# Node update of a message-passing network: copies of transposed features and sums moved ahead in the engines' orders

## The edit

The per-group loops of three engines are unrolled into fixed orders. ScalarE copies the transposed features of the first two groups ahead of the first sigmoid, and later ones ahead of the tanh, or of the sigmoid, of an earlier group. TensorE transposes one group, at two places two groups, ahead of the products. VectorE does the sums of up to three groups ahead of the states. The operations themselves, their sizes, buffers and waits stay.

```diff
--- before.py
+++ after.py
@@ -70,7 +70,7 @@
 LO_CH = 13
 PICK_ROWS = BATCHES + 2
 SLOT_FILL = ZERO // (TB * P // D) * (TB * P // D)
-assert BATCHES * TB == TILES and ITERS * 2 == BATCHES and ITERS > CH
+assert GROUPS == 7 and BATCHES * TB == TILES and ITERS * 2 == BATCHES and ITERS > CH
 
 
 def chunks(g):
@@ -580,14 +580,38 @@
                     .then_inc(mht_ready, 1)
 
             def gates_out(rounds, steps):
-                for g in range(GROUPS):
-                    transposed(g, rounds)
+
+                def sigmoid(g):
                     act.wait_ge(node_made, rounds * GROUPS + (g + 1))
                     gp = node_ps[g % 2][:, :].rearrange("p (c f) -> p c f", f=4 * D)
                     nc.scalar.activation(gates[:, chunks(g), :], gp[:, 0:group_size(g), 0:2 * D], ACT.Sigmoid)\
                         .then_inc(rz_ready, 1)
+
+                def tanh(g):
                     act.wait_ge(pre_ready, steps * GROUPS + (g + 1))
                     nc.scalar.activation(cand2[:, chunks(g), :], cand[:, chunks(g), :], ACT.Tanh).then_inc(n_ready, 1)
+
+                transposed(0, rounds)
+                transposed(1, rounds)
+                sigmoid(0)
+                transposed(2, rounds)
+                tanh(0)
+                sigmoid(1)
+                tanh(1)
+                sigmoid(2)
+                transposed(3, rounds)
+                tanh(2)
+                sigmoid(3)
+                transposed(4, rounds)
+                tanh(3)
+                sigmoid(4)
+                transposed(5, rounds)
+                tanh(4)
+                transposed(6, rounds)
+                sigmoid(5)
+                tanh(5)
+                sigmoid(6)
+                tanh(6)
 
             first_features(0)
 
@@ -940,30 +964,45 @@
                     stage(1 - u, bass.ds(batch * NPE, NPE), bass.ds(batch * ROWS, ROWS))
 
             def update(rounds, steps, loaded, base, parts=True):
-                for g in range(GROUPS + 1):
-                    if g < GROUPS:
-
-                        k = group_size(g)
-                        dve.wait_ge(agg_in[g], loaded(k))
-                        a = agg[:, chunks(g), :]
-                        link(nc.vector.tensor_tensor(a, a, conv_sb[:, :].unsqueeze(1).broadcast_to([P, k, D]),
-                                                     ALU.add), base)
-                        nc.vector.tensor_scalar_max(mh[:, chunks(g), 0:D], a, 0.0).then_inc(m_ready, 1)
-                    if g > 0:
-
-                        q = g - 1
-                        k = group_size(q)
-                        c1, c2 = cand[:, chunks(q), :], cand2[:, chunks(q), :]
-                        dve.wait_ge(rz_ready, steps * GROUPS + (q + 1))
-                        gp = node_ps[q % 2][:, :].rearrange("p (c f) -> p c f", f=4 * D)
-                        link(nc.vector.tensor_tensor(c1, gates[:, chunks(q), 0:D], gp[:, 0:k, 3 * D:4 * D],
-                                                     ALU.mult), base)
-                        nc.vector.tensor_tensor(c1, c1, gp[:, 0:k, 2 * D:3 * D], ALU.add).then_inc(pre_ready, 1)
-
-                        dve.wait_ge(n_ready, steps * GROUPS + (q + 1))
-                        link(nc.vector.tensor_tensor(c1, mh[:, chunks(q), D:2 * D], c2, ALU.subtract), base)
-                        link(nc.vector.tensor_tensor(c1, c1, gates[:, chunks(q), D:2 * D], ALU.mult), base)
-                        nc.vector.tensor_tensor(mh[:, chunks(q), D:2 * D], c1, c2, ALU.add).then_inc(h_ready, 1)
+
+                def sums(g):
+
+                    k = group_size(g)
+                    dve.wait_ge(agg_in[g], loaded(k))
+                    a = agg[:, chunks(g), :]
+                    link(nc.vector.tensor_tensor(a, a, conv_sb[:, :].unsqueeze(1).broadcast_to([P, k, D]),
+                                                 ALU.add), base)
+                    nc.vector.tensor_scalar_max(mh[:, chunks(g), 0:D], a, 0.0).then_inc(m_ready, 1)
+
+                def state(q):
+
+                    k = group_size(q)
+                    c1, c2 = cand[:, chunks(q), :], cand2[:, chunks(q), :]
+                    dve.wait_ge(rz_ready, steps * GROUPS + (q + 1))
+                    gp = node_ps[q % 2][:, :].rearrange("p (c f) -> p c f", f=4 * D)
+                    link(nc.vector.tensor_tensor(c1, gates[:, chunks(q), 0:D], gp[:, 0:k, 3 * D:4 * D],
+                                                 ALU.mult), base)
+                    nc.vector.tensor_tensor(c1, c1, gp[:, 0:k, 2 * D:3 * D], ALU.add).then_inc(pre_ready, 1)
+
+                    dve.wait_ge(n_ready, steps * GROUPS + (q + 1))
+                    link(nc.vector.tensor_tensor(c1, mh[:, chunks(q), D:2 * D], c2, ALU.subtract), base)
+                    link(nc.vector.tensor_tensor(c1, c1, gates[:, chunks(q), D:2 * D], ALU.mult), base)
+                    nc.vector.tensor_tensor(mh[:, chunks(q), D:2 * D], c1, c2, ALU.add).then_inc(h_ready, 1)
+
+                sums(0)
+                sums(1)
+                sums(2)
+                state(0)
+                sums(3)
+                state(1)
+                state(2)
+                sums(4)
+                state(3)
+                sums(5)
+                sums(6)
+                state(4)
+                state(5)
+                state(6)
                 if parts:
                     dve.wait_ge(h_ready, rounds * GROUPS + GROUPS)
                     split(base)
@@ -1138,12 +1177,30 @@
                     products(g, rounds * GROUPS, w_lin_sb)
 
             def gate_products(rounds, steps):
-                for g in range(GROUPS):
+
+                def features(g):
                     transposes(g, rounds * GROUPS, rounds * GROUPS + (g + 1))
+
+                def gate(g):
                     if g >= 2:
 
                         pe.wait_ge(pre_ready, steps * GROUPS + (g - 1))
                     products(g, rounds * GROUPS, w_gru_sb)
+
+                features(0)
+                features(1)
+                gate(0)
+                features(2)
+                gate(1)
+                gate(2)
+                features(3)
+                gate(3)
+                features(4)
+                gate(4)
+                features(5)
+                features(6)
+                gate(5)
+                gate(6)
 
 
             pe.wait_ge(dst_ready, 1)
```

## The program it belongs to

```python
h = relu(layernorm(x))                      # 3125 nodes, 32 features
out = h = relu(h @ lin0_w.T + lin0_b)
eh = relu(e_feat @ en1_w.T + en1_b)         # 103125 edges, 128 hidden
w_e = (eh @ en2_w.T + en2_b).reshape(-1, 32, 32)
for _ in range(6):                          # STEPS
    msg = einsum('ei,eio->eo', out[src], w_e)
    agg = segment_sum(msg, dst, 3125) + conv_bias
    m = relu(agg)
    # GRU cell
    r = sigmoid(ir + hr); z = sigmoid(iz + hz)   # from m @ wih.T + bih, h @ whh.T + bhh
    n = tanh(inn + r * hn)
    out = h = (1.0 - z) * n + z * h
return x + out
```

## The kernel as it stood

| | before |
|---|---|
| time, median of 3 runs | 4702.75 us (4698.92 to 4707.15) |
| profiled execution, its own time | 4699.82 us |
| span of its trace | 4698.0 us |
| TensorE busy | 4413.8 us, 94% |
| VectorE busy | 3602.5 us, 77% |
| ScalarE busy | 1928.6 us, 41% |
| GpSimd busy | 3458.6 us, 74% |
| chain that ended last, by engine | POOL 39%, PE 32%, issue 19%, DVE 4%, DMA 4% |
| granted TensorE clock, 4640 to 4659 us and 4659 to 4665 us | 1.00 and 1.00 |
| granted TensorE clock, 4665 to 4686 us (most of the last update) | 0.53 |

### Its profile

How to read it: one execution, slowest core, us unless ns; L and a number is a source line. 1 busy time by engine, 2 the same in 40 slices (tenths; PEclk the granted TensorE clock), 3 DMA queues, 4 the chain that set the end, 5 groups by cost and what they waited for, 6 DMA issues and landing times.

```text
span 4698.0 us, 118998 instructions
## 1 busy us (share of the span) xinstructions
PE 4413.8 (94%) x40243; PEld 3947.1 (84%) x40243; DVE 3602.5 (77%) x5931; ACT 1928.6 (41%) x4489; POOL 3458.6 (74%) x3573
## 2 busy tenths in 40 slices
PE   7999999699999989999979999988999997999997
PEld 6999999588888878888868888877888886888886
DVE  8777776487887767887768787867888886888786
ACT  3555555243444334444424444433444443444443
POOL 5777777477777767777767777776777776777776
PEclk8999999799999989999979999988999998999998
DMA  4444444244444334444424343433444443444443
GB/s 109 116 116 117 116 123 116 71 109 109 117 111 109 98 83 110 117 109 116 110 71 110 109 116 109 111 89 95 115 109 109 116 111 73 118 109 109 109 112 80
DMA packets 339907, 500.51 MB, mean 107 GB/s; under 512 B 135898, under 2 KB 289308, under 8 KB 339880
## 3 DMA queue, kind: packets, MB, share of 16 engines
q1 hardware_dynamic: 189566, 436.55, 30.7%
q0 software_dynamic: 113920, 58.55, 8.8%
q10 hardware_dynamic: 36394, 5.07, 0.7%
HBM read 437.75 MB, written 62.13 MB: 106 GB/s over the span
## 4 chain that ended last, share of the span: by engine, by line
POOL 39%; PE 32%; issue 19%; DVE 4%; DMA 4%; ACT 1%; POOLq 1%; DVEq 0%; ACTq 0%
POOL xg L486 39%; PE g_ps L1202 14%; PE cand_ps L1186 5%; PE eh_ps L1168 4%; PE slot_bank L1236 3%; DMA xg<-node_table,idx_now 3%; PE slot_bank L1219 3%; PE cand_ps L1120 1%; PE eh_ps L1186 1%; DVE xm L872 1%; PE slot_bank L1246 0%; POOL agg L500 0%; ACT mh_t L579 0%; PE slot_bank L1239 0%; POOLq L478 0%
## 5 line engine op out<-in xcount | busy, mean ns | idle before, releaser
L486 POOL DMA_INDIRECT xg<-node_table,idx_now x3410 | 3309.3, 970 | 1140.7 <-issue 1119.7
L1202 PE MATMUL g_ps<-xm,eh 128*128 128x224 f32 x9672 | 2226.1, 367 | 66.9 <-DVE xm L872 66.8
L627 ACT COPY g_sb<-g_ps 128x448 f32<-128x448 f32 (+1 forms) x2604 | 1335.7, 526 | 1593.5 <-PE g_ps L1202 1586.8
L1202 PEld LDWEIGHTS g_ps<-xm,eh 128*128 128x128 f32 x9672 | 1766.4, 194 | 233.2 <-issue 102.2
L872 DVE TENSOR_TENSOR xm<-xg,mask_bank 128x1344 f32<-128x1344 f32 x744 | 1240.2, 1667 | 299.1 <-DMA xg<-node_table,idx_now 289.0
L1186 PE MATMUL cand_ps<-h_parts,pick 128*128 128x416 f32 (+1 forms) x3224 | 839.2, 387 | 16.4 <-DVE pick L849 14.3
L891 DVE TENSOR_TENSOR kept<-cand_ps,chunk_mask 128x416 f32<-128x416 f32 x806 | 468.4, 588 | 427.0 <-PE cand_ps L1186 408.3
L896 DVE TENSOR_REDUCE xg<-kept 128x64 f32<-128x832 f32 (+1 forms) x744 | 732.2, 984 | 25.5
L1186 PEld LDWEIGHTS cand_ps<-h_parts,pick 128*128 128x128 f32 x3224 | 604.2, 196 | 28.7 <-DVE h_parts L838 14.5
L1186 PE MATMUL eh_ps<-h_parts,pick 128*128 128x416 f32 (+1 forms) x2480 | 560.1, 368 | 22.8 <-DVE h_parts L838 22.8
L1236 PE MATMUL slot_bank<-g_sb,w_sb 128*32 128x182 f32 x11904 | 497.5, 319 | 3.1 <-ACT g_sb L627 3.1
(11 more groups left out here) (142 smaller groups left out, 1684.6 us busy)
## 6 DMA issues: line engine op xcount, KB each, us to landing
eh<-eh_rows SPq DMA_DIRECT2D x311, 832.0 KB
lo_now<-lo_rows SPq DMA_DIRECT2D x374, 256.0 KB
xg<-node_table,idx_now POOLq DMA_INDIRECT x3410
eh_rows<-eh SPq DMA_DIRECT2D x63, 832.0 KB, 3.8
attr<-attr_t SPq DMA_DIRECT2D x63, 214.5 KB
slot_rows<-slot_sb ACTq DMA_DIRECT2D x186, 22.8 KB
node_table<-mh SPq DMA_DIRECT2D x42, 64.0 KB
agg<-slot_rows,row_idx POOLq DMA_INDIRECT x150, 2.4
```

Source lines behind the costliest of these rows:

```text
L486: pool.indirect_dma_start(xg[u][:, t, :], None, table, bass.IndirectOffsetOnAxis(ap=idx_now[u][:, t:t + 1], axis=0))\
L627: nc.scalar.copy(g_sb[:, :, t:t + k, :], g_ps[q % G_BANKS][:, 0:k * TC].rearrange("k (t i r) -> k i t r", i=D, r=SLOTS))\
L1202: last = nc.tensor.matmul(g_ps[q % G_BANKS][:, (t % 2) * TC:(t % 2 + 1) * TC], eh[u][:, t * K:(t + 1) * K], xm[u][:, t, :, :].rearrange("p ...
```

## Timing with the edit

Run time stayed within half a per cent, down by 0.39%.

| | before | after |
|---|---|---|
| time, median of 6 runs each, same chip | 4705.69 us (4698.92 to 4710.17) | 4687.42 us (4683.04 to 4688.45) |
| profiled execution, its own time | 4699.82 us | 4685.67 us |
| span of its trace | 4698.0 us | 4683.9 us |

The ratio after to before is 0.9961, with a 95% interval of 0.9948 to 0.9974: about 18 us less, and by the interval between 12 and 25. Busy times hardly moved (PE 4413.8 to 4411.3 us, DVE 3602.5 to 3601.8), as is right for a change of order alone. In the new kernel the sums are L973, the last state operation L990, the gates' products L1159, the transposes L1150.

A forecast was written before the change was run, and what follows sets the result against it. Each update was taken as bounded by the gather stream or the chain ending in the copy. Gains of 4 x 2.5 + 1.6, about 11.5 us of 4702.75, gave 4691.5 us, range 4682 to 4703.

The forecast's parts named there:

- The chain with the copy behind the tanh, or the gathers, bounds an update: Six node updates, some 30 us each: bound by 25 GpSimd gathers, or by products, sigmoid, VectorE operations, tanh, then copy.
- The change takes the copies out of the chain: Node updates: the next group's feature copy no longer waits behind the tanh, leaving the gathers plus a tail as limit.
- The new order can't end before the gathers plus a tail of about 8.6 us: End of each node update: after the gathers land, a tail of about 8.6 us from group 5's sum remains.
- The first update gains nothing, the last 1.6 us: First node update already waits for its gathers, so gains nothing; the last would end at 4684.1, gaining 1.6 us.
- The four between gain 2.5 us each: Updates between first and last: 1.6 to 4 us each, estimated from how far sums lag gathers; 2.5 taken.
- TensorE's clock could stay low for longer into each next step: Steps after updates: added waits keep the clock low, costing 1 us or more each; about 4709 us, slower given 0.08.

## Review

### Why the prediction was right in the main, and too small in one term

**The main cause.** The old order made each group of an update wait for the copy of its transposed features, which ScalarE did only behind the tanh of the group before; the copy moved ahead of that tanh, and nothing else, took the kernel from 4695.32 to 4681.59 us, some seven tenths of the whole change by the ratios to the kernel before on the same chip (0.9972 against 0.9961; their intervals, 0.9962 to 0.9982 and 0.9948 to 0.9974, overlap, so the share is rough). The profiles agree: from the first gather to the end the five later updates took 43.43 us in the mean before, 40.91 with that copy moved alone and 40.01 with the whole change. The period of a group at the low clock fell from 4.07 to 3.66 us. What makes the other three tenths wasn't separated: TensorE's new order, and ScalarE's copies further ahead, were not run without the rest. VectorE's earlier sums alone changed nothing (4697.28 us, a ratio of 1.0005 with an interval that holds 1). They are needed for the rest, by the waits in the program (it wasn't tried): where ScalarE copies group 2 ahead of the first tanh, the sums of group 2 can't stay behind the states of group 0, which wait for that tanh.

**"The chain with the copy behind the tanh, or the gathers, bounds an update": right.** With 18 of the 25 sum gathers of an update left out, the old order still took 27.34 us from first sum to end in the mean of updates 2 to 6 (27.59 with all of them), so its chain was the bound there. With all gathers, the first update took the same time in both orders: 39.98 and 39.83 us from its first gather to the end.

**"The change takes the copies out of the chain": half right.** The copy no longer stands behind the sigmoid, the two VectorE operations and the tanh, but it stays in a chain of its own, which the prediction did not reckon: with 18 of the 25 gathers left out, a group of the new order takes 3.66 us, products (2.05), transposes (1.06) and copy (0.58) in a row. That didn't hurt the forecast, since the gathers bounded the new order first, but the next bound is close behind: without the 18 gathers, updates 2 to 6 got only 1.6 us shorter between first sum and end (22.70 against 24.28 us).

**"The new order can't end before the gathers plus a tail of about 8.6 us": right.** The tail, from the start of the sum of group 5 to the end of the last state operation, measured 8.17 to 8.64 us, in four of the six updates about 8.2, and the updates ended 39.7 to 40.5 us after their first gather.

The page DMA: Bandwidth & Descriptors of the Trainium skill, in the section on the anatomy of one DMA on the SWDGE path, gives about 2.0 us plus the bytes at 436 GB/s for a DMA issued from GpSimd. For the 16 KB of one gather (128 rows of 32 floats) that would be an estimate of 2.04 us; the trace measured 2.4 us from issue to landing, and 2.4 is what the sum used.

**"The first update gains nothing, the last 1.6 us": right.** From first gather to end they gained 0.15 and 1.84 us.

**"The four between gain 2.5 us each": too small, and the term that was mis-sized.** They gained 3.96, 5.94, 4.10 and 1.27 us, 3.8 in the mean and 15.3 in all, where 10 had been reckoned (2.5 from a range of 1.6 to 4 whose upper end came from no row). The lag, from the issue of group 5's last gather to VectorE's sum of that group, was worked out only for the last update, where the sum began 2.66 us after the issue of its last gather, which is 0.26 us more than the gather needs (the prediction put it at 0.24); in updates 2, 3 and 4 that lag was 5.27, 6.58 and 4.90 us, and the new order brought it to 2.97, 2.36 and 2.46. In update 3 of the kernel before:

```profile
2406.56 0.94 POOL L500 DMA_INDIRECT agg<-slot_rows,row_idx  x1 [0.30 <-issue]
...
2413.14 0.28 DVE L949 TENSOR_TENSOR agg<-agg,conv_sb 128x128 f32<-128x128 f32 x1
```

The prediction's own rule, the lag beyond 2.4 us plus the tail beyond 8.6 us, gives 4.2, 5.5, 3.8 and 1.2 us with each update's own lag and tail, 14.8 in all: the rule held, and the size of the lag was wrong.

Two things made the lag longer in these updates than in the last. In updates 3 and 4 the first sum itself came later, 17.31 and 16.29 us after the first gather against 15.35 in the last (15.61 in update 2); why wasn't followed. And the chain from the first sum to the sum of group 5 took 18.91, 18.48 and 17.57 us against 16.64. This second part followed TensorE's clock, by the windows between first sum and end of the kernel before:

```profile
1634.90:1663.80 28.90, 18.62 (x75) 14.71 (x75) 12.66 (x49) 7.89 (x22) 12.30 (x13) 0.50 0.16 23
2394.70:2423.10 28.40, 18.36 (x78) 14.60 (x76) 12.58 (x49) 7.89 (x22) 10.70 (x12) 0.53 0.16 22
...
4659.10:4685.70 26.60, 16.02 (x80) 12.65 (x79) 13.04 (x49) 7.89 (x22) 12.36 (x13) 0.63 0.17 24
```

The columns are the window, its length, busy time and count of PE, weight loads, DVE, ACT and POOL, the granted clock, the DMA share and GB/s. Where the clock fell to its lower level right at the update's start (0.50 in the mean), the first products took 2.08 us and the update 28.9 us; where it stayed at the full level through the first two groups (0.63 in the mean), the products there took 1.16 us and the update 26.6 us. The last update, the one read most closely, was one of the two of the later five that lagged least. All gains together are 17.3 us against 11.6 by the prediction's sum (4 x 2.5 + 1.6, given there as about 11.5); the medians moved by 18.3 us, with an interval of 12 to 25.

**"TensorE's clock could stay low for longer into each next step": this did not happen.** VectorE's first product of the gathered rows began 11.1 to 11.3 us after an update's end before, and 11.2 to 11.4 us after the change. In the 40 us behind the end of an update the granted clock was 0.73 to 0.85 before and 0.72 to 0.88 after. In the updates themselves it was 0.50 to 0.63 before and 0.50 to 0.64 after, 0.56 in the mean of the six both times, though single updates moved (the fourth from 0.56 to 0.64, the fifth from 0.63 to 0.55): a longer full clock is no part of the gain as a whole either. The page TensorE: Matmul & The Clock Gate of the Trainium skill says, in the part on the clock gate, that the throttled state is the default and that activity releases it; the trace of the kernel before agrees in that the clock was 1.00 in the batches just ahead of the last update (PE busy 14.72 of 19 us) and 0.53 from 4665 to 4686 us of the update (PE busy 12.76 of 21 us).

### What to carry to other kernels

Where engines run in program order, an operation that is ready but stands behind one that waits is part of that chain: look in the timeline for a copy that starts right behind a tanh it has nothing to do with, and count the period that it makes. Before sizing such a gain, find the second bound (here the gathers, plus a tail that the order can't shorten) and measure the distance to it in every repetition of the stage, since one repetition need not be typical. Where several engines' orders are changed together, try each alone: here one moved copy carried most of the gain, another engine's new order carried none by itself, and what the third's was worth stayed open because it was not tried alone.

### What the runs showed of the hardware

Updates 2 to 6 of the kernel before differ by up to 2.3 us from first sum to end (26.58 to 28.86 us), by how long the granted clock stays at its full level: over the first 5 us it was 0.52 in the slowest of them and 1.00 in the two fastest, and all five were at the lower level later on. The kernel before took 4705.69 us on one chip and 4695.32 us on another, a difference of 0.22%, more than half of the change itself, so a change of this size can be read only from times of one chip.
